# Second feed-forward: gate and up matmuls as halves of 64 rows, in two passes over the input chunks

**Trace summary.** One profiled execution on the slowest core, in us unless ns is written; L12 is line 12 of the kernel. 1 busy time (PEld: TensorE's weight loads), 2 busy tenths in 40 slices (PEclk: granted clock), 3 DMA queues, 4 the chain that ended last, 5 costly groups with the idle time before them and its releaser, 6 DMA issues. The chain is left out here.

```text
span 2935.8 us, 35309 instructions; the slowest of 8 cores (2905.1 to 2935.8 us)
## 1 busy us (share of the span) xinstructions
PE 2337.9 (80%) x11156; PEld 1001.6 (34%) x11156; DVE 1114.3 (38%) x2056; ACT 1223.2 (42%) x1734; POOL 166.4 (6%) x271
## 2 busy tenths in 40 slices
PE   4888887878883769999985976666666849999996
PEld 1222222222221324444432633334333314444442
DVE  3444445445553330000022255555555343413420
ACT  1467655667782133113122145565555431111110
POOL 1010111111111000000000000000000000010000
PEclk8899988889887889999997965555555879999998
DMA  8133434534346032332212010000000045575527
GB/s 101 51 105 98 133 101 140 123 105 125 113 142 211 10 72 86 72 72 72 54 33 43 1 30 1 1 1 1 1 1 1 1 63 74 87 83 61 87 22 157
DMA packets 209425, 200.90 MB, mean 68 GB/s; under 512 B 130592, under 2 KB 177696, under 8 KB 208736
## 3 DMA queue, kind: packets, MB, share of 16 engines
q0 software_dynamic: 107328, 139.48, 23.4%
q1 hardware_dynamic: 101920, 59.16, 7.9%
HBM read 228.76 MB, written 25.43 MB: 87 GB/s over the span
## 5 line engine op out<-in xcount | busy, mean ns | idle before, releaser
L642 ACT ACTIVATE P<-S,NEGC 128x1024 bf16<-128x1024 f32 x512 | 551.4, 1122 | 234.7 <-PE S L510 208.3
L527 PE MATMUL G<-P,V 128*128 128x512 bf16 x1024 | 334.5, 411 | 5.8 <-DVE TU L682 4.8
L510 PE MATMUL S<-QP,KP 64*128 64x512 bf16 x1024 | 214.7, 414 | 35.4 <-ACT P L642 27.0
L1032 PE MATMUL PH<-XLNA,W1S 128*128 128x512 bf16 x1024 | 223.5, 382 | 15.2 <-DMA W1S<-w1b 14.1
L1046 PE MATMUL PH<-HSB,W2S 128*128 128x512 bf16 x1024 | 221.3, 379 | 2.1 <-ACT HSB L1057 2.1
L1495 PE MATMUL PGU<-XLN,WGS 128*128 128x512 bf16 x768 | 183.1, 382 | 26.4 <-DMA WUS<-wu 26.4
L1280 PE MATMUL PZB<-Z,ONES_B 1*64 1x256 bf16 x128 | 49.6, 387 | 174.8 <-DVE Y L1419 174.8
L1076 DVE TENSOR_TENSOR X<-X,TF 128x512 f32<-128x512 f32 x32 | 22.1, 692 | 434.1 <-ACT TF L1066 434.1
L1501 PE MATMUL PGU<-XLN,WUS 128*128 128x512 bf16 x768 | 182.7, 381 | 0.0
L1528 ACT ACTIVATE SGT<-PGU 128x512 bf16<-128x512 f32 x96 | 57.3, 597 | 269.7 <-PE PGU L1495 269.7
L1515 PE MATMUL PDN<-HH,WDS 128*128 128x512 bf16 x768 | 166.2, 379 | 2.9 <-DVE HH L1548 2.3
(11 more groups left out here) (208 smaller groups left out, 3263.3 us busy)
## 6 DMA issues: line engine op xcount, KB each, us to landing
WSL<-w POOLq DMA_DIRECT2D x128, 512.0 KB, 4.7
W1S<-w1b SPq DMA_DIRECT2D x16, 1024.0 KB, 5.2
W2S<-w2b SPq DMA_DIRECT2D x16, 1024.0 KB, 6.6
WGS<-wg POOLq DMA_DIRECT2D x12, 1024.0 KB, 9.6
WUS<-wu POOLq DMA_DIRECT2D x12, 1024.0 KB, 13.9
WDS<-wd POOLq DMA_DIRECT2D x16, 768.0 KB, 8.2
RB<-rden SPq DMA_DIRECT2D x64, 128.0 KB, 4.3
w1b<-WTB POOLq DMA_DIRECT2D x32, 256.0 KB, 4.0
```

What stands on the lines that cost most here:

```text
L510: m = e.matmul(S[:, (i % 2) * 1024 + aa * 512: (i % 2) * 1024 + aa * 512 + 512], KP[pr % 2][64 * aa:64 * aa + 64, kt * 128:(kt + 1) * 128] ...
L527: m = e.matmul(G[b % 2][:, aa * 512:(aa + 1) * 512], V0[:, v0:v0 + 128], P[i % 4][:, aa * 512:(aa + 1) * 512], start=(kt == 0), stop=(kt = ...
L642: e.activation(P[i % 4][:, :], S[:, (i % 2) * 1024:(i % 2) * 1024 + 1024], AF.Exp, bias=NEGC[pr % 2][:, 0:1]).then_inc(s_exp, 1)
L1032: i = e.matmul(PH1[:, (g % 4) * 512:(g % 4) * 512 + 512], W1S[fb % 2][:, c * 512 + fi * 128: c * 512 + fi * 128 + 128], XLN[:, x0: x0 + 51 ...
```

**Timings so far.**

- median of 3 executions: 2945.51 us (2934.53 to 2950.66)
- span of the profiled execution, its own time: 2935.8 us, the slowest of 8 cores (2905.1 to 2935.8)
- TensorE matmuls (PE) busy: 2337.9 us, 80%
- VectorE (DVE) busy: 1114.3 us, 38%
- ScalarE (ACT) busy: 1223.2 us, 42%
- gate matmuls, L1495: 768 of 128 x 512, 183.1 us busy, mean 382 ns; idle before them 26.4 us, all for a load
- up matmuls, L1501: 768 of 128 x 512, 182.7 us busy, mean 381 ns; idle 0.0
- sigmoid, L1528: 96 of 597 ns
- products TT, L1545, and HH, L1548: 96 each, of 687 and 688 ns

**Computes.**

```python
def _L1_ffn_ref(x, w_gate, w_up, w_down):
    wg, wu, wd = (w.astype(x.dtype) * (1.0 / 127.0) for w in (w_gate, w_up, w_down))
    gate = jnp.einsum('bsd,hd->bsh', x, wg)
    up = jnp.einsum('bsd,hd->bsh', x, wu)
    h = jax.nn.silu(gate) * up
    return jnp.einsum('bsh,dh->bsd', h, wd)

x = x + _L1_ffn_ref(_layernorm(x, axis=-1), L1_ffn_w_gate, L1_ffn_w_up, L1_ffn_w_down)
```

**Patch.** Each full matmul (128 rows) becomes two of 64 rows: the lower half is partitions 0 to 63 of weights and input, the upper half 64 to 127. In a first pass, over the 8 chunks, the lower half of gate stands beside the upper half of up; in a second, the upper half of gate beside the lower half of up, into the same banks. The first pass is made for both columns, then the second for both; a new semaphore, `gu_half`, sets the second behind the first. The computed values are the same but for the order of sums; sigmoid, products, loads and the down product are unchanged.

```diff
--- before.py
+++ after.py
@@ -1462,6 +1462,7 @@
     d_wd = [sem("d_wd0"), sem("d_wd1")]
     g_mm = sem("g_mm")
     up_mm = sem("up_mm")
+    gu_half = sem("gu_half")
     g_sig = sem("g_sig")
     g_h = sem("g_h")
     n_mm = sem("n_mm")
@@ -1480,6 +1481,10 @@
         NG1 = NFB1 * 4 * NCOL
         NG2 = NFC * NCOL
 
+        def gate_up(g):
+            return (PGU[:, (g % 2) * 512:(g % 2) * 512 + 512],
+                    PGU[:, 1024 + (g % 2) * 512: 1024 + (g % 2) * 512 + 512])
+
         def ffn1_pe(e):
             for tch in range(NTCH):
                 for fb in range(NFB1):
@@ -1490,18 +1495,30 @@
                             g = gi * 4 * NCOL + fi * NCOL + col
                             if g > 1:
                                 e.wait_ge(g_h, g - 1)
-                            x0 = tch * TCH + col * 512
+                            pg, pu = gate_up(g)
                             for c in range(NFC):
-                                i = e.matmul(PGU[:, (g % 2) * 512:(g % 2) * 512 + 512],
-                                             WGS[fb % 2][:, c * 512 + fi * 128: c * 512 + fi * 128 + 128],
-                                             XLN3[:, c * T + x0: c * T + x0 + 512],
-                                             start=(c == 0), stop=(c == NFC - 1))
-                            i.then_inc(g_mm, 1)
+                                w0 = c * 512 + fi * 128
+                                x1 = c * T + tch * TCH + col * 512
+                                e.matmul(pg, WGS[fb % 2][0:64, w0:w0 + 128],
+                                         XLN3[0:64, x1:x1 + 512], start=(c == 0), stop=False)
+                                i = e.matmul(pu, WUS[fb % 2][64:128, w0:w0 + 128],
+                                             XLN3[64:128, x1:x1 + 512], start=(c == 0), stop=False)
+                            i.then_inc(gu_half, 1)
+                        for col in range(NCOL):
+                            g = gi * 4 * NCOL + fi * NCOL + col
+                            e.wait_ge(gu_half, g + 1)
+                            pg, pu = gate_up(g)
                             for c in range(NFC):
-                                i = e.matmul(PGU[:, 1024 + (g % 2) * 512: 1024 + (g % 2) * 512 + 512],
-                                             WUS[fb % 2][:, c * 512 + fi * 128: c * 512 + fi * 128 + 128],
-                                             XLN3[:, c * T + x0: c * T + x0 + 512],
-                                             start=(c == 0), stop=(c == NFC - 1))
+                                w0 = c * 512 + fi * 128
+                                x1 = c * T + tch * TCH + col * 512
+                                i = e.matmul(pg, WGS[fb % 2][64:128, w0:w0 + 128],
+                                             XLN3[64:128, x1:x1 + 512],
+                                             start=False, stop=(c == NFC - 1))
+                                if c == NFC - 1:
+                                    i.then_inc(g_mm, 1)
+                                i = e.matmul(pu, WUS[fb % 2][0:64, w0:w0 + 128],
+                                             XLN3[0:64, x1:x1 + 512],
+                                             start=False, stop=(c == NFC - 1))
                             i.then_inc(up_mm, 1)
                 e.wait_ge(g_h, NG1 * (tch + 1))
                 for dcc in range(NFC):
```

**Estimate beforehand.** The prediction took TensorE as the bound; with perfect pairs, 1.2 to 1.4 us of shown drain for each of 48 pairs of tiles, some 60 to 70 us over 2946, gave 3012 us, 8 in 10 between 2985 and 3105.

**Effect.** Slower: a run takes 2.7% more time than it did.

The changed kernel takes 3033.73 us (median; executions of 3011.59, 3033.73 and 3116.66 us) against 2945.51 us, inside the range given. The mean of the other two, 3022.66 us, is 1.0269 times the mean of before, 95% interval 1.0157 to 1.0381: it is slower.

The account below looks back on a forecast made before the run.

Parts of the forecast that it names:

- the range given: Time of the whole changed kernel: 8 in 10 between 2985 and 3105 us, with 3012 us as likeliest.
- the change takes no work off TensorE: Gate and up products: 3,072 half matmuls remove no columns; at best a pair costs one full matmul, about 329 us altogether.
- halves run side by side: Gate and up: two halves overlap as in attention's scores, 0.39 us for two; without any overlap, 329 us more.
- The doubt beside it: Gate and up pairs: each may show 0.1 us of weight load, about 150 us over 1,536, with the drain then hidden.
- The drain: Gate's sigmoid and two products after its last matmul: about 2.4 us against a 1.7 us pass, 0.7 to 0.9 lost.
- The sum: Drain losses at both columns: 1.2 to 1.4 us for each of 48 pairs of tiles, some 60 to 70 us.
- the second term: Second column of each pair of tiles: its sigmoid waits for the first column's HH, losing about 0.5 us more.
- The way by which the change might not have been slower: Gate and up: pairs at 0.21 us and a drain shorter than a pass, 2946 us; chance of within 0.5%: 0.07.

**Why the prediction was right.**

The main cause, shown: the change reopens the banks of both columns right behind their second pass, so that TensorE waits for sigmoid and two products in nearly every pair of tiles. That is some 65 us of the 73 by which the stretch from the first gate to the last down matmul grew (503 to 576 us). With a third bank each for gate and up, and the halves and passes untouched, the waits for `HH`, the last of the products, fell from 49.6 to 0.2 us, the stretch to 507.5 to 510.5 us, and the kernel took 1.0049 times the time of before (1.0015 to 1.0084), against 1.0269 (1.0157 to 1.0381) with two banks.

- That the change takes no work off TensorE held. Two halves of 64 rows side by side cost one slot of 0.21 us, so 3,072 halves were as long as 1,536 full matmuls: with the third bank 233 pairs filled 50 us, where 234 full matmuls did before.
- That halves run side by side was read from the scores of attention, and held. The doubt beside it, that each pair shows a further 0.1 us of weight load as at the scores, fell: inside a run of halves no such gap stands (a slot stays 0.21 us), also not where lower gate beside upper up turns into upper gate beside lower up (0.22 us from pair to pair). In the attention the gap stands where full and half matmuls change over. The Trainium skill has matmuls in different row groups start about 4 ns apart ("TensorE: Matmul & The Clock Gate", The mechanism, and Measured speedup vs the span model); the trace agrees that they run together, but has some 20 ns between starts here.
- The drain was forecast at 2.4 us against a pass of 1.7, with 0.7 to 0.9 us lost at the first column and about 0.5 at the second. It took 2.49 us, and 0.91 and 0.52 us were lost, a little more than forecast. The sum took 48 pairs of tiles; the trace has 92 waits, that is 46 pairs, and so some 65 us for a forecast of 60 to 70. With two tiles for the sigmoid the second term alone went, and the stretch shrank from 576 to 548 us. The Trainium skill warns that packing speeds up the matmuls and not the emptying of their banks ("TensorEngine Tiling (Array Packing)", PSUM Bottleneck); here the packing did not even speed the matmuls up, and the emptying became the limit through the order alone.
- That the order and not the halves is to blame was confirmed from the other side: full matmuls in the order of the change lost 60 of the 73 us. The 13 us between are not a price of 64 rows in the matmuls, since with a third bank there is none of it to be seen; 11 come from gate's last half ending together with up's instead of a slot before, the rest lies in the down product.
- Too small was the sum, 66 us where 88 were measured between the medians. It had no term for the down product, which waits for the last `HH` for 6 us in place of 2.3 and, on core 2, then runs at a lower clock for some 4 us behind each of two waits (169.9 us of busy time for 166.2): some 8 us, which with the 65 make the 73. On top of that, two cores of the profiled execution ran the last down product at a clock of 0.81, one of them for 187 us of busy time instead of 170, and that core is the slowest; in the trace of before the down product is busy for 165 to 166 us on every core.
- That the forecast of 3012 us meets the execution of 3011.59 us, in which no core's mean clock was below 0.835, so closely is luck: with the 73 us of the trace the sum would have been some 3019 us, and the executions of the kernel before lie 16 us apart.
- The way by which the change might not have been slower, a drain shorter than a pass, could be read as unlikely from the trace of before: 2.4 us of ScalarE and VectorE work against 8 slots of 0.214 us.

**What to carry to other kernels.**

When matmuls are reordered, compare for every accumulator the time from its last matmul to its reopening with the time of what reads it: here TensorE's time for the matmuls stayed the same, but the cover (the matmuls that run meanwhile) shrank from 3.4 to 1.7 us against a drain of 2.5. Halves of 64 rows that ran in pairs were here neither faster nor slower than full matmuls (233 pairs and 234 full matmuls in 50 us); the order that came with them had its price (73 us), which a third bank took away but for some 6 us. Before calling an engine with slack harmless, look at its latency: VectorE was busy for 16.6 us of 50 and ScalarE for 7.2, and the two still set the pace.

**What the runs showed of the hardware.**

- Weights of a half were loaded while a matmul on the same 64 rows was under way, at no cost: with a third bank, 233 pairs with 464 loads in 50 us of fully busy TensorE.
- Short regular waits did not lower the clock in that stretch. With the change TensorE was idle in two places in every 8.3 us, 43.61 us busy of 50, and the granted clock stayed at 1.00 (2.4 GHz). The Trainium skill tells of a kernel where such idle moments between groups made the clock oscillate ("TensorE: Matmul & The Clock Gate", A second HAM failure mode: psum-queue depth-cycling); no such thing shows in that stretch.
- Behind the longer wait ahead of the down product the clock did fall on some cores. On core 2, after a wait of 3.2 us, the mean grant was 0.61 from 2872 to 2876 us, with 12 matmuls in 4 us, and 1.00 behind that. On core 7 it stayed at 1.00 behind the same wait.
- On cores 4 and 5 of the profiled execution the granted clock was 0.81 through nearly all of the last down product, though TensorE was fully busy. On core 5 it had come to 0.81 more than 10 us before that product, in the gate and up matmuls; on core 4 it did some 6 us into the product, after a dip as on core 2. Core 2 had the same wait (3.2 us at most) and went back to 1.00, as did core 6, of the same die as cores 4 and 5. Why they differed stays open.
